# New order of the work of a step on four engines, in a fused block of attention and mixture of experts

**Profiler page.** The page is one execution under the profiler, slowest core; times in us unless marked ns, Lnnn a source line. Parts: engine busy times, 40 slices in busy tenths (PEclk is TensorE's granted clock), DMA queues, the critical chain, the costliest instruction groups (busy, mean ns, idle before and its releaser), DMA issues.

```text
span 132.9 us, 4393 instructions
## 1 busy us (share of the span) xinstructions
PE 123.2 (93%) x1512; PEld 105.7 (80%) x1512; DVE 112.7 (85%) x365; ACT 97.3 (73%) x278; POOL 93.8 (71%) x218
## 2 busy tenths in 40 slices
PE   6997789997999999999999999998999999999972
PEld 6985657776697979797988979796978878889862
DVE  3099899999898989898989989898999999977851
ACT  2369999969698797969696969697686969655620
POOL 1056336989788787898786869998658787888520
PEclk9999999999999999999999999999999999999999
DMA  4996010000002010201011010102000000000010
GB/s 113 252 395 250 5 39 2 7 0 5 0 2 59 5 59 5 59 7 51 11 26 39 20 44 0 59 7 62 0 25 0 22 5 0 20 25 20 2 39 20
DMA packets 5637, 5.86 MB, mean 44 GB/s; under 512 B 624, under 2 KB 4848, under 8 KB 5616
## 3 DMA queue, kind: packets, MB, share of 16 engines
q1 hardware_dynamic: 5040, 5.05, 12.3%
q10 hardware_dynamic: 576, 0.53, 1.3%
HBM read 4.54 MB, written 1.05 MB: 42 GB/s over the span
## 4 chain that ended last, share of the span: by engine, by line
PE 35%; DVE 24%; ACT 23%; issue 9%; DMA 5%; ACTq 1%; DVEq 0%
PE ps_o L831 7%; DVE sg L590 6%; ACT hT L376 6%; ACT pT L351 5%; DMA cb<-consts_b 5%; ACT th L366 5%; PE ps_o L760 4%; ACT probs L345 4%; DVE row_max L523 3%; DVE probs L530 3%; PE ps_g L779 3%; PE ps_s L745 3%; PE ps_g L783 3%; PE ps_qkv L706 3%; PE ps_g L785 2%
## 5 line engine op out<-in xcount | busy, mean ns | idle before, releaser
L247 POOL TENSOR_TENSOR hw<-hu,rw 128x256 f32<-128x256 f32 (+1 forms) x31 | 22.2, 726 | 7.6 <-DVE hu L597 6.5
L258 POOL TENSOR_TENSOR km<-kT,ca 128x512 f32<-128x512 f32 x15 | 15.7, 1046 | 11.6 <-ACT kT L320 11.6
L345 ACT ACTIVATE probs<-probs,rstd 128x512 f32<-128x512 f32 x32 | 21.8, 717 | 0.3 <-DVE probs L530 0.2
L831 PE MATMUL ps_o<-we,hT 128*128 128x128 f32 x160 | 20.6, 276 | 0.6 <-ACT hT L376 0.6
L831 PEld LDWEIGHTS ps_o<-we,hT 128*128 128x128 f32 x160 | 19.9, 191 | 0.9 <-issue 0.9
L530 DVE TENSOR_TENSOR probs<-ps_s,row_max 128x512 f32<-128x512 f32 x32 | 20.4, 668 | 0.1
L523 DVE TENSOR_REDUCE row_max<-ps_s 128x16 f32<-128x1024 f32 x16 | 19.3, 1209 | 0.3 <-PE ps_s L728 0.3
L590 DVE SCALAR_TENSOR_TENSOR sg<-th,ps_g 128x384 f32<-128x384 f32 (+1 forms) x30 | 14.3, 478 | 6.0 <-ACT th L366 5.7
L745 PE MATMUL ps_s<-cb,probs 128*128 128x128 f32 x104 | 15.5, 274 | 1.0 <-ACT probs L345 1.0
L366 ACT ACTIVATE th<-ps_g 128x384 f32<-128x384 f32 (+1 forms) x30 | 13.6, 453 | 3.8 <-PE ps_g L785 3.1
L351 ACT COPY pT<-ps_s 128x512 f32<-128x512 f32 x26 | 15.5, 596 | 1.2 <-PE ps_s L745 0.2
(11 more groups left out here) (121 smaller groups left out, 318.2 us busy)
## 6 DMA issues: line engine op xcount, KB each, us to landing
ctx<-ctx_x SPq DMA_DIRECT2D x13, 128.0 KB, 2.3
out<-x_all SPq DMA_DIRECT2D x16, 64.0 KB, 1.5
x_all<-x SPq DMA_DIRECT2D x2, 384.0 KB, 7.6
we<-w_ffn SPq DMA_DIRECT2D x1, 576.0 KB, 7.8
we<-w_ffn SPq DMA_DIRECT2D x1, 388.0 KB, 6.2
ctx<-ctx_x ACTq DMA_DIRECT2D x3, 128.0 KB, 5.5
ca<-consts_a SPq DMA_DIRECT2D x1, 258.0 KB, 3.2
x_all<-x SPq DMA_DIRECT2D x1, 256.0 KB, 5.3
```

Of the source, the lines that this page charges most:

```text
L247: eng.tensor_tensor(hw[:, part[f]].rearrange("p (e f) -> p e f", f=FE), hu[:, part[f]].rearrange("p (e f) -> p e f", f=FE), rw[:, e0:e1].r ...
L345: act.activation(half, half, ACT.Exp, scale=rstd1[:, t:t + 1]).then_inc(probs_ready[c], 1)
L831: mm = pe.matmul(Y2, hT[:, c, :], we[:, E_D + P * c:E_D + P * (c + 1)], start=(c == 0), stop=(c == CHUNKS - 1))
```

**Timings so far.**

| What | Value |
|---|---|
| time, median of 3 runs | 134.74 us (134.68 to 135.13) |
| profiled execution, its own time | 134.72 us |
| span of the profiled execution | 132.9 us |
| TensorE matmul busy | 123.2 us (93%), 1512 instructions |
| TensorE weight load busy | 105.7 us (80%) |
| VectorE busy | 112.7 us (85%), 365 instructions |
| ScalarE busy | 97.3 us (73%), 278 instructions |
| GpSimd busy | 93.8 us (71%), 218 instructions |
| chain that ended last, by engine | PE 35%, DVE 24%, ACT 23%, issue 9%, DMA 5% |

**Reference program.**

```python
def _L0_xattn_ref(query, kv_source, w_q, w_k, w_v, w_o):
    q = (query @ w_q.T).reshape(B, T_q, N_HEADS, HEAD_DIM)
    k = (kv_source @ w_k.T).reshape(B, T_kv, N_HEADS, HEAD_DIM)
    v = (kv_source @ w_v.T).reshape(B, T_kv, N_HEADS, HEAD_DIM)
    scale = HEAD_DIM ** (-0.5)
    attn = jax.nn.softmax(jnp.einsum('bqhd,bkhd->bhqk', q, k) * scale, axis=-1)
    out = jnp.einsum('bhqk,bkhd->bqhd', attn, v).reshape(B, T_q, D_MODEL)
    return out @ w_o.T

def _L0_ffn_ref(x, Wr, Wg, Wu, Wd, Sg, Su, Sd, expert_bias):
    logits = xf @ Wr + expert_bias
    top_v, top_i = jax.lax.top_k(logits, K)
    probs = jax.nn.softmax(top_v, axis=-1)
    rw = jnp.zeros_like(logits).at[jnp.arange(T)[:, None], top_i].set(probs)
    gate = jnp.einsum('td,edf->tef', xf, Wg)
    up = jnp.einsum('td,edf->tef', xf, Wu)
    h = jax.nn.silu(gate) * up
    eo = jnp.einsum('tef,efd->ted', h, Wd)
    out = jnp.einsum('te,ted->td', rw, eo)
    return out + jax.nn.silu(xf @ Sg) * (xf @ Su) @ Sd

x = x + jnp.tanh(g_xattn[0]) * _L0_xattn_ref(_layernorm(x, axis=-1), ctx_1024, ...)
x = x + jnp.tanh(g_ffn[0]) * _L0_ffn_ref(_layernorm(x, axis=-1), ...)
```

**Patch.** Only the order of the calls changes; every operation and every wait inside the functions stays as it was. TensorE's step opens with the weighted values of tile s - 1, then takes scores, the transpose of the norm, projections and the down projection, and the gates after them; the transposes of products and of softmax weights alternate. ScalarE copies the values of tile s + 1 inside the step instead of those of tile s in the next one, copies the second part of the products after the second tanh and takes the router's ratio last. VectorE gates the second part at the end of the step instead of at the start of the next one, turns the values first, and takes the residual of the down projection after the softmax's shifts. GpSimd's weighing moves from the start of a step to the end of the step before. The written-out steps at both ends have new orders too. The core of the diff, with the middle steps of ScalarE, GpSimd, VectorE and TensorE in this order:

```diff
...
             exponentials(2, 1); copy_values(3); copy_probs(2, 0); second_norm(0); copy_probs(2, 1); copy_keys(4)
-            copy_second_norm(0); round_weights(1); exponentials(3, 0); tanh(0, 0); exponentials(3, 1)
-            copy_probs(3, 0); copy_queries(4); copy_probs(3, 1); top_ratio(0); tanh(0, 1)
+            copy_second_norm(0); copy_queries(4); exponentials(3, 0); exponentials(3, 1); tanh(0, 0)
+            copy_probs(3, 0); copy_probs(3, 1); tanh(0, 1); top_ratio(0); copy_values(4)
             for s in range(4, 13):
                 second_norm(s - 3)
-                copy_values(s)
                 copy_second_norm(s - 3)
                 copy_keys(s + 1)
                 copy_queries(s + 1)
+                copy_values(s + 1)
+                exponentials(s, 0)
                 tanh(s - 3, 0)
-                exponentials(s, 0)
                 exponentials(s, 1)
-                top_ratio(s - 3)
+                copy_products(s - 4, 0)
                 copy_probs(s, 0)
-                copy_products(s - 4, 0)
-                copy_products(s - 4, 1)
                 copy_probs(s, 1)
                 tanh(s - 3, 1)
-            second_norm(10); copy_values(13); copy_second_norm(10); copy_keys(14); copy_queries(14); tanh(10, 0)
-            exponentials(13, 0); exponentials(13, 1); top_ratio(10); copy_probs(13, 0); second_norm(11)
-            copy_probs(13, 1); tanh(10, 1); copy_products(9, 0); copy_products(9, 1); copy_second_norm(11)
+                copy_products(s - 4, 1)
+                top_ratio(s - 3)
+            second_norm(10); copy_second_norm(10); copy_keys(14); copy_queries(14); exponentials(13, 0); tanh(10, 0)
...
-            masked_keys(pool, 1); first_inverse_roots(0); masked_keys(pool, 2); split_weights(0)
-            masked_keys(pool, 3); second_inverse_root(0); first_inverse_roots(1); split_weights(1)
-            masked_keys(pool, 4); second_inverse_root(1); top_share(0); top_picks(0)
+            masked_keys(pool, 1); first_inverse_roots(0); masked_keys(pool, 2); split_weights(0); split_weights(1)
+            masked_keys(pool, 3); second_inverse_root(0); masked_keys(pool, 4); first_inverse_roots(1)
+            second_inverse_root(1); top_share(0); top_picks(0); router_weights(0); weigh(pool, 0, 0)
+            weigh(pool, 0, 1)
             for s in range(4, 13):
-                router_weights(s - 4)
-                weigh(pool, s - 4, 0)
-                weigh(pool, s - 4, 1)
                 masked_keys(pool, s + 1)
                 second_inverse_root(s - 2)
                 top_share(s - 3)
                 top_picks(s - 3)
+                router_weights(s - 3)
+                weigh(pool, s - 3, 0)
+                weigh(pool, s - 3, 1)
                 if s % ROOTS == ROOTS - 1:
                     first_inverse_roots((s + 1) // ROOTS)
+            second_inverse_root(11); masked_keys(pool, 14); top_share(10); top_picks(10); router_weights(10)
...
-            inverse_denominators(2); second_stats(1); divided_values(2); gated(0, 0); attention_output(2)
-            second_mean(1); router_logits(0); gated_up(0, 0); router_max(0); first_residual(2); router_index(0)
-            tile_stats(8)
+            tile_stats(5); tile_mean(5); maximum(1); shift(1, 0); shift(1, 1); values_turned(0)
+            router_logits(0); second_mean(1); gated_up(0, 0); first_residual(2); router_max(0); second_stats(2)
+            gated(0, 1); router_index(0); tile_stats(8); gated_up(0, 1); second_mean(2)
             for s in range(4, 13):
-                gated(s - 4, 1)
-                second_stats(s - 2)
+                values_turned(s - 1)
                 maximum(s)
                 second_norm_rest(s - 3)
-                gated_up(s - 4, 1)
-                values_turned(s - 1)
                 shift(s, 0)
                 shift(s, 1)
                 inverse_denominators(s - 1)
-                second_mean(s - 2)
+                if s >= 5:
+                    second_residual(s - 5)
+                divided_values(s - 1)
+                attention_output(s - 1)
                 router_logits(s - 3)
-                divided_values(s - 1)
-                router_max(s - 3)
                 if s + 4 < n_tiles:
                     tile_mean(s + 4)
-                attention_output(s - 1)
                 gated(s - 3, 0)
-                if s >= 5:
-                    second_residual(s - 5)
+                router_max(s - 3)
+                gated_up(s - 3, 0)
+                first_residual(s - 1)
+                second_stats(s - 1)
                 router_index(s - 3)
-                gated_up(s - 3, 0)
                 if s + 5 < n_tiles:
                     tile_stats(s + 5)
-                first_residual(s - 1)
+            values_turned(12); maximum(13); second_norm_rest(10); shift(13, 0); inverse_denominators(12)
...
-            scores(3); probs_transposed(2, 0); probs_transposed(2, 1); output_projection(1); projections(4)
-            second_norm_transposed(0); weighted_values(2); gate(0, 0); up(0, 0); probs_transposed(3, 0)
+            probs_transposed(2, 0); scores(3); probs_transposed(2, 1); output_projection(1); projections(4)
+            second_norm_transposed(0); weighted_values(2); gate(0, 0); probs_transposed(3, 0); up(0, 0)
             probs_transposed(3, 1); output_projection(2); gate(0, 1); up(0, 1)
             for s in range(4, 13):
+                weighted_values(s - 1)
                 scores(s)
                 second_norm_transposed(s - 3)
-                weighted_values(s - 1)
                 projections(s + 1)
+                if s >= 5:
+                    down(s - 5)
                 gate(s - 3, 0)
                 up(s - 3, 0)
-                if s >= 5:
-                    down(s - 5)
+                products_transposed(s - 4, 0)
                 probs_transposed(s, 0)
-                products_transposed(s - 4, 0)
+                output_projection(s - 1)
                 products_transposed(s - 4, 1)
                 probs_transposed(s, 1)
-                output_projection(s - 1)
                 gate(s - 3, 1)
                 up(s - 3, 1)
-            scores(13); second_norm_transposed(10); weighted_values(12); projections(14); gate(10, 0); up(10, 0)
-            down(8); products_transposed(9, 0); probs_transposed(13, 0); products_transposed(9, 1)
-            probs_transposed(13, 1); output_projection(12); gate(10, 1); up(10, 1); weighted_values(13)
+            weighted_values(12); scores(13); second_norm_transposed(10); projections(14); down(8); gate(10, 0)
+            up(10, 0); probs_transposed(13, 0); products_transposed(9, 0); gate(10, 1); probs_transposed(13, 1)
+            output_projection(12); products_transposed(9, 1); up(10, 1); second_norm_transposed(11)
...
```

More of the change, by code:

```diff
@@ L377, in copy_products @@
                          hT_bank(f).rearrange("p (c t) -> p c t", t=P)).then_inc(hT_copied[f], 1)
[L379 to L382, removed]
+            copy_keys(0); copy_queries(0); copy_keys(1); copy_values(0); gate_factors(); copy_queries(1)
+            copy_values(1); copy_keys(2); copy_queries(2); exponentials(0, 0); exponentials(0, 1); round_weights(0)
+            copy_probs(0, 0); copy_probs(0, 1); exponentials(1, 0); copy_values(2); exponentials(1, 1)
+            round_weights(1); copy_probs(1, 0); copy_keys(3); copy_probs(1, 1); copy_queries(3); exponentials(2, 0)
             exponentials(2, 1); copy_values(3); copy_probs(2, 0); second_norm(0); copy_probs(2, 1); copy_keys(4)
-            copy_second_norm(0); round_weights(1); exponentials(3, 0); tanh(0, 0); exponentials(3, 1)
-            copy_probs(3, 0); copy_queries(4); copy_probs(3, 1); top_ratio(0); tanh(0, 1)
+            copy_second_norm(0); copy_queries(4); exponentials(3, 0); exponentials(3, 1); tanh(0, 0)
+            copy_probs(3, 0); copy_probs(3, 1); tanh(0, 1); top_ratio(0); copy_values(4)
             for s in range(4, 13):
                 second_norm(s - 3)
-                copy_values(s)
                 copy_second_norm(s - 3)
@@ L402, in _ @@
-            exponentials(13, 0); exponentials(13, 1); top_ratio(10); copy_probs(13, 0); second_norm(11)
-            copy_probs(13, 1); tanh(10, 1); copy_products(9, 0); copy_products(9, 1); copy_second_norm(11)
-            tanh(11, 0); copy_values(14); exponentials(14, 0); exponentials(14, 1); copy_keys(15)
-            copy_products(10, 0); copy_probs(14, 0); top_ratio(11); copy_probs(14, 1); tanh(11, 1); second_norm(12)
-            copy_products(10, 1); copy_queries(15); copy_second_norm(12); copy_values(15); tanh(12, 0)
@@ new lines, in _ @@
+            second_norm(10); copy_second_norm(10); copy_keys(14); copy_queries(14); exponentials(13, 0); tanh(10, 0)
+            exponentials(13, 1); copy_probs(13, 0); top_ratio(10); tanh(10, 1); second_norm(11); copy_probs(13, 1)
+            copy_products(9, 0); copy_products(9, 1); copy_second_norm(11); copy_values(14); tanh(11, 0)
```

(89 more changed lines are left out.)

**Outcome.** New time over old: 1.0486, so slower.

The changed kernel takes 141.77 us (median; 140.43 to 141.95) against 134.88 us of the kernel before, measured beside it: 1.0486 times as long, with a 95% interval of 1.0429 to 1.0542, or 6.9 us slower. The profiled execution took 140.43 us with a span of 138.6 us.

What follows compares the result with a forecast made beforehand. The prediction took TensorE as nearly full in nine middle steps of 7.10 us; a gain near 0.3 us each gives 2.7 us, less about 0.5 for the ends leaves 2.2 us, so 132.5 us, range 130.7 to 135.2.

Steps and rivals of the forecast that it cites:

- The step on the gating: Middle steps, TensorE: values and scores ahead of the norm's transpose cut its 0.53 to 0.59 us wait to about 0.25.
- The step on the gain: Nine middle steps: the shorter wait ahead of the norm's transpose saves near 0.3 us a step, 2.7 us in all.
- The rival: ScalarE's late ratio delays GpSimd's weighing; products some 0.5 us late stop TensorE; steps about 7.3 us, 136.5 us; slower: chance 0.22.
- The term for the ends: Opening and closing steps, chains of latency: their new order costs about 0.5 us, taken off the 2.7 us gain.

**Why the prediction was wrong.**

Forecast was 132.5 us, with 130.7 to 135.2 as the range; the kernel takes 141.77 us, 6.9 us more than before.

**The main cause is a call that the prediction did not look at.** On GpSimd the inverse roots of the first norm are taken for four tiles at once, in every fourth step. The new order puts the weighing ahead of them, and the weighing hangs on the router's ratio, which ScalarE now takes last. The exponentials of tiles 8 and 12 therefore wait 2.48 us each for the roots, TensorE waits 2.0 us behind them, and these two steps take 9.32 and 9.69 us instead of 7.10 and 7.34. With the roots alone put ahead of the router's share, the changed kernel takes 136.42 us: 5.35 of the 6.9 us are back, and 3.8 of the 5.7 us by which the profiled span had grown. With the roots alone put behind the weighing in the kernel before, that kernel takes 136.63 us, 1.6 us more. The sum of the prediction had nine equal steps; two of them were not.

**The step on the gating: its wait ahead of the norm's transpose shrinks from 0.53 to 0.59 us to about 0.25.** The transpose's wait for the gating shrank further: 5.1 us in the middle steps became 0.4 us. The gating was rightly forecast to be done in time; what the wait was worth was not.

**The step on the gain: 0.3 us in each of nine steps.** This step failed. The ordinary step went from 7.10 to 7.22 us. The 0.53 to 0.59 us were idle time of TensorE's weight loads, and the prediction took what would go of them as time that the step gains. Most of that time TensorE's matmuls ran on: in the kernel before, the scores end at 70.07 us, by the modelled end, and the matmul of the transpose starts at 70.21. By the starts of the matmuls, the way from the scores to the transpose fell by 0.21 us (0.83 to 0.62). Elsewhere on TensorE the new order costs more, which the prediction put at nothing: the transposes of softmax weights and products and the output projection, which now stands between them, took 0.38 us more (1.57 us from 52.70 to 54.27 before, 1.95 us from 46.57 to 48.52 after), and the rest of the step 0.05 us less.

A part of that loss is the router's ratio, which ScalarE now takes last. With the roots ahead and the ratio taken earlier too, the stretch of transposes took 1.79 us instead of 1.95 and the step 7.10 us, so the ratio's late place is shown to cost 0.1 us. The way is read from the trace: ratio, router's share and picks, weighing, then VectorE's division, which the weighing holds up, then the output projection, for which TensorE waits 0.15 us, the transposes behind it, a copy of softmax weights, second tanh, second copy of products, and the ratio again. From one held-up division's end to the next (54.32 to 61.53) pass 7.21 us. That the division is a link of this circle is argued and not isolated by a run: with one of its operands in PSUM it was no longer held up, but other calls ahead of it made it start later, and the step took 7.27 us. Pulling apart pairs of dependent calls on VectorE left the step at 7.21 us, so VectorE's full row did not set it. What sets 7.10 us, the same number in the kernel before and in the new order with an early ratio, stays open. TensorE itself is the nearest candidate, with matmuls busy 6.97 and 6.99 us of it, but their ends are modelled, and no run took work off TensorE.

**The rival: a late ratio makes products late to their transposes, 136.5 us.** The late engine was named rightly, and the way to the loss was not. In the middle steps of the new trace the transposes of the products never wait for the weighing. GpSimd's lateness reached the end by the roots queued behind the weighing, and in a smaller part, as far as the trace shows, by the division. With the roots put ahead the time is 136.42 us; that it lies beside the 136.5 of this rival is chance, as the ordinary step was 7.21 and not 7.3 us, and the opening was late.

**The term for the ends: about 0.5 us.** The net is near it, by luck: two larger parts nearly cancel that the term did not name. The opening and the first new step cost 1.84 us up to the maximum of tile 5, and the end gives 1.42 us back from the maximum of tile 13 on, 0.42 us in all. With the roots ahead and the calls before the loop put back in their old order, the maximum of tile 5 came 0.92 us earlier and the kernel took 135.89 us instead of 136.42, so about half of the opening's lateness lies in its order.

**What to carry to other kernels.**

When calls are put in a new order, list for each engine also the calls that run only in some steps, and write down who reads their result next: a queue in order turns one late operand into a wait for everything behind it. Put rare work with an early deadline where that engine waits anyway; here 1.3 us of roots fitted almost wholly into the 0.98 us in which GpSimd stood idle and cost 0.26 us. An idle time in the row of TensorE's weight loads is not one of TensorE while its matmuls run: here a load stood idle for 0.59 us, and 0.21 us a step could be had there. Measure such a wait by the distance between the starts of the matmuls around it, and ask what the new order costs at other places of the same engine, here 0.38 us. The distance between two starts of the same call, step by step, showed at once which two steps had lost the time, and runs that move one call showed why.

**What the runs showed of the hardware.**

VectorE's division of two SBUF tensors is held up by GpSimd's weighing and masking, which read SBUF. In the changed kernel it ended 0.14 to 0.15 us after GpSimd's weighing in each ordinary step and took 0.44 to 0.45 us, and where it met the whole of a masking it took 1.05 us, against 0.29 us alone; with one operand in PSUM it took 0.29 us in each step in which it was so placed, also beside a masking. The Trainium skill has this hold-up too, in "SBUF — State Buffer", section "Who interferes with whom": a VectorE instruction with two SBUF inputs contends with a GpSimd instruction that reads SBUF, since its second input comes through a shared read interface. These traces agree, by the 0.45 us beside 0.29. The waits view does not list the hold-up, as the time lies inside the instruction's own duration.
